# One fp32 product per batch and tile for the attention output, in place of three products of high and low parts

## The diff under test

The parts avh and avl of the weighted values and the parts of W_out are not made any more; W_out is kept whole in w_out. A u tile is four products of fp32 operands. Only wh and wl of the other two weights remain. The buffer avh, which the head also used for staging, is now named staged. Because the low part's subtraction no longer orders GpSimd behind the reading of vv, the gather of the ends waits for the u products of the chunk before it.

```diff
-        avh, avl = sb("avh", [P, CB, E], F32R), sb("avl", [P, CB, E], F32R)
-        wh, wl = sb("wh", [P, 3, D], F32R), sb("wl", [P, 3, D], F32R)
+        staged = sb("staged", [P, CB, E], F32R)
+        wh, wl = sb("wh", [P, 2, D], F32R), sb("wl", [P, 2, D], F32R)
+        w_out = sb("w_out", [P, D])
...
 def gather_ends(cc):                                   # GpSimd
                 if cc == 0:
                     pool.wait_ge(tv_free, 1)
+                else:
+                    pool.wait_ge(u2_ready, ET * cc)
...
 def body(c, attend):                                   # GpSimd
-                if attend:
-                    for p in range(2):
-                        pool.wait_ge(av_hi, 2 * (c - 1) + p + 1)
-                        pool.tensor_tensor(avl[:, 2 * p:2 * p + 2, :], vv[:, 2 * p:2 * p + 2, :],
-                                           avh[:, 2 * p:2 * p + 2, :].bitcast(F32), ALU.subtract).then_inc(av_lo, 1)
...
 # ScalarE: in the chunks ahead of the copies of s, in the tail ahead of u_hi
-            def av_copy(cc, p):
-                act.wait_ge(av_ready, 2 * cc + p + 1)
-                act.activation(avh[:, 2 * p:2 * p + 2, :], vv[:, 2 * p:2 * p + 2, :], ACT.Copy).then_inc(av_hi, 1)
...
-                    act.activation(wh[:, :, :].rearrange("p i e -> p (i e)"), att[0][:, 0:3 * D], ACT.Copy).then_inc(w_hi, 1)
+                    act.activation(wh[:, :, :].rearrange("p i e -> p (i e)"), att[0][:, 0:2 * D], ACT.Copy).then_inc(w_hi, 1)
+                    act.activation(w_out[:, :], att[0][:, 2 * D:3 * D], ACT.Copy).then_inc(w_hi, 1)
...
 def u_tile(cc, t):                                     # TensorE
                 for b in range(CB):
                     if t == 0:
-                        pe.wait_ge(av_lo, 2 * cc + b // 2 + 1)
-                    mm = accumulate(att[t][:, b * D:(b + 1) * D], passes(avh[:, b, es], avl[:, b, es], wh[:, 2, :], wl[:, 2, :]))
+                        pe.wait_ge(av_ready, 2 * cc + b // 2 + 1)
+                    mm = pe.matmul(att[t][:, b * D:(b + 1) * D], vv[:, b, es], w_out[:, :], start=True, stop=True)
                 mm.then_inc(u2_ready, 1)
...
 def edge_index():                                      # VectorE
-                dve.wait_ge(w_hi, 1)
-                dve.tensor_tensor(wl[:, :, :].rearrange("p i e -> p (i e)"), att[0][:, 0:3 * D],
+                dve.wait_ge(w_hi, 2)
+                dve.tensor_tensor(wl[:, :, :].rearrange("p i e -> p (i e)"), att[0][:, 0:2 * D],
...
 def tail(cc):                                          # VectorE
-                for p in range(2):
-                    dve.wait_ge(av_hi, 2 * cc + p + 1)
-                    dve.tensor_tensor(avl[:, 2 * p:2 * p + 2, :], vv[:, 2 * p:2 * p + 2, :],
-                                      avh[:, 2 * p:2 * p + 2, :].bitcast(F32), ALU.subtract).then_inc(av_lo, 1)
```

More of the change, by code:

```diff
@@ L168, in graph_kernel @@
         u012 = sb("u012", [P, NT, 2 * BABY])
-        staged = avh
         urows, c_cols, c_rows = r2[:, 0, :], bias[:, 0, :], bias[:, 1, :]
@@ L241, in graph_kernel @@
         attn_ready = sem("attn_ready")
-        head_ready, av_ready, av_hi, av_lo = sem("head_ready"), sem("av_ready"), sem("av_hi"), sem("av_lo")
+        head_ready, av_ready = sem("head_ready"), sem("av_ready")
         u2_ready, u2_hi, u2_lo = sem("u2_ready"), sem("u2_hi"), sem("u2_lo")
@@ L682, in body @@
                 y_copy(c, 3, 1)
-                if attend:
-                    for p in range(2):
-                        av_copy(c - 1, p)
                 for t in range(NT):
@@ L703, in tail @@
                     normalise(1, cc - 1, t, r2)
-                for p in range(2):
-                    av_copy(cc, p)
                 for t in range(ET):
```

## The program it belongs to

```python
def _L1_gnn_ref(H, W_lin, W_val, a, W_out, A0, src, dst):
    Xq = (H @ W_lin.T).reshape(bt, n, h, dh)
    Xv = (H @ W_val.T).reshape(bt, n, h, dh)
    ...
    attn = ex / denom[src]                       # softmax over the edges of one source
    Vt = Xv[:, dst].transpose(1, 0, 2, 3)
    Y = jax.ops.segment_sum(attn[..., None] * Vt, src, num_segments=n)
    Y = Y.transpose(1, 0, 2, 3).reshape(bt, n, d)
    return Y @ W_out.T

x = _layernorm(x + _L0_gnn_ref(x, adj, ...), axis=-1)
x = _layernorm(x + _L1_gnn_ref(x, W_lin, W_val, a, W_out, adj, src, dst), axis=-1)
```

## The kernel as it stood

| | |
|---|---|
| time, median of 3 (lowest to highest) | 402.57 us (402.38 to 402.58) |
| the profiled execution, its time | 402.46 us |
| its span | 400.6 us |
| TensorE matmul busy | 380.4 us (95%) |
| VectorE / ScalarE / GpSimd busy | 252.9 / 146.1 / 115.8 us |
| TensorE in the chain that ended last | 83% of the span |
| mean granted clock of TensorE | 0.995 of full speed |

### One profiled run, no edit

The page is one execution under the profiler, slowest core; times in us unless marked ns, Lnnn a source line. Parts: engine busy times, 40 slices in busy tenths (PEclk is TensorE's granted clock), DMA queues, the critical chain, the costliest instruction groups (busy, mean ns, idle before and its releaser), DMA issues.

```text
span 400.6 us, 5421 instructions
## 1 busy us (share of the span) xinstructions
PE 380.4 (95%) x1954; PEld 328.6 (82%) x1954; DVE 252.9 (63%) x733; ACT 146.1 (36%) x317; POOL 115.8 (29%) x139
## 2 busy tenths in 40 slices
PE   4999999999999999999999999999999999988990
PEld 3778898899888988998889989888899898865670
DVE  6888847355595353866566439656664486667876
ACT  3321322241206233214062762231536722245453
POOL 3601040030014500051666400417573001083114
PEclk9999999999999999999999999999999999999997
DMA  7200000300002400600544105215431130141015
GB/s 218 51 2 0 0 2 0 108 0 2 0 0 80 132 2 0 185 26 26 102 114 128 52 26 153 85 54 79 132 106 52 54 105 2 52 79 27 4 52 158
DMA packets 26943, 24.54 MB, mean 61 GB/s; under 512 B 2978, under 2 KB 20260, under 8 KB 26916
## 3 DMA queue, kind: packets, MB, share of 16 engines
q1 hardware_dynamic: 23348, 17.90, 14.3%
q0 software_dynamic: 2752, 6.29, 7.6%
q10 hardware_dynamic: 816, 0.00, 0.1%
HBM read 15.28 MB, written 8.91 MB: 60 GB/s over the span
## 4 chain that ended last, share of the span: by engine, by line
PE 83%; DVE 7%; issue 3%; POOL 3%; ACT 2%; DMA 1%; SPq 0%; DVEq 0%; POOLq 0%
PE yps L723 25%; PE left L791 22%; PE left L813 16%; PE att L723 6%; PE yps L756 6%; PE att L779 2%; PE att L820 1%; POOL rstd L496 1%; POOL r L439 1%; PE yps L735 1%; DMA r<-in_adj_dram 1%; DVE tv L1276 1%; DVE st L1292 1%; DVE xraw L1329 1%; DVE y2l L1343 0%
## 5 line engine op out<-in xcount | busy, mean ns | idle before, releaser
L723 PE MATMUL yps<-rh,kth 128*128 128x384 f32 x192 | 65.1, 339 | 0.0
L723 PE MATMUL yps<-rh,ktl 128*128 128x384 f32 x192 | 64.3, 335 | 0.0
L723 PE MATMUL yps<-rl,kth 128*128 128x384 f32 x192 | 64.2, 334 | 0.0
L1234 DVE TENSOR_TENSOR ktl<-left,kth 128x512 fp32r<-128x512 f32 x32 | 22.0, 688 | 39.0 <-ACT kth L545 38.9
L1242 DVE TENSOR_TENSOR y2l<-yps,y2h 128x256 fp32r<-128x256 f32 x32 | 13.6, 424 | 49.3 <-ACT y L569 49.1
L568 ACT ACTIVATE y2h<-yps 128x256 fp32r<-128x256 f32 x32 | 12.3, 385 | 75.5 <-PE yps L723 75.5
L401 POOL CAST xh<-xraw 128x512 fp32r<-128x512 f32 x15 | 9.7, 643 | 94.8 <-DVE attn L1371 55.0
L723 PEld LDWEIGHTS yps<-rh,kth 128*128 128x128 f32 x192 | 36.1, 188 | 0.5 <-issue 0.2
L723 PEld LDWEIGHTS yps<-rl,kth 128*128 128x128 f32 x192 | 36.1, 188 | 0.3
L723 PEld LDWEIGHTS yps<-rh,ktl 128*128 128x128 f32 x192 | 36.0, 188 | 0.0
L553 ACT ACTIVATE y<-y,shift,rstd 128x128 f32<-128x128 f32 x48 | 19.5, 483 | 35.8 <-POOL shift L417 26.8
(11 more groups left out here) (301 smaller groups left out, 908.1 us busy)
## 6 DMA issues: line engine op xcount, KB each, us to landing
xraw<-in_x_dram SPq DMA_DIRECT2D x16, 256.0 KB, 4.1
x_rows<-y SPq DMA_DIRECT2D x12, 256.0 KB, 2.0
r<-x_rows SPq DMA_DIRECT2D x3, 1024.0 KB, 5.7
out_dram<-r SPq DMA_DIRECT2D x12, 256.0 KB, 2.3
u_rows_d<-tv SPq DMA_DIRECT2D x6, 256.0 KB, 2.1
r<-in_adj_dram SPq DMA_DIRECT2D x4, 256.0 KB, 4.1
out_dram<-xraw SPq DMA_DIRECT2D x4, 256.0 KB, 2.6
r<-u_rows_d,small POOLq DMA_INDIRECT x12, 5.2
```

The source lines that it names most:

```text
L723: mm = pe.matmul(out_ap, l, r, start=(i == 0), stop=(i == len(todo) - 1))
L1234: dve.tensor_tensor(ktl[:, b % 2, j, :], left[(j - 1) % 2][:, :], kth[:, b % 2, j, :].bitcast(F32), ALU.subtract).then_inc(left_free, 1)
```

## Timing with the edit

The edit saved 1.0% of the run time.

The changed kernel takes 398.71 us (median of 5, 398.55 to 400.33) against 402.58 us beside it on the chip. The ratio is 0.9895, with a 95% interval from 0.9872 to 0.9918: 3.9 us less.

The account below looks back on a forecast made before the run. The prediction took TensorE to bound the stretch where the change acts. From 402.6 us it took 2.9 us for the chunks and 1.0 us for the tail, giving 398.7 us; it predicted 398.6 us, range 397.5 to 399.8 us.

Parts of the forecast that it names:

- A u tile falls by 0.49 us: TensorE, each u tile: four fp32 products priced like the bias products, 0.80 us, in place of twelve products at 1.29 us.
- The copies and subtractions were hidden in the chunks, and their removal gives nothing there: Middle chunks: no TensorE product waits for ScalarE's copy or GpSimd's subtraction, so removing them gains nothing there.
- Six tiles, 2.9 us, all on the path: Three chunks with successors: six u tiles in TensorE's unbroken sequence save 0.49 us each, 2.9 us, all on the path.
- The tail gains 0.54 us by the wait and 0.49 us by the shorter tile: Tail, first u tile: TensorE's 0.54 us idling for the low part goes and the tile ends 0.49 us sooner; 1.0 us.
- The extra copy of W_out in the head is hidden: Head of the kernel: the added copy of W_out was claimed to be hidden.
- The way it could have gone slower: u tiles: fp32 products take about 1.6 us a tile, costing 6 x 0.31 us, 404.2 us in all; slower given 0.03.

## Review

### Why the prediction came out at the right time, with two terms that did not hold

The main cause is TensorE's time on the six u tiles in the chunks, 0.48 us less on each, with no parts left beside them to take its place: 2.5 us of the 3.9. The other 1.2 us is the tail, where both the wait for the parts and the length of the tile were exposed. With the fp32 products in the chunks alone the kernel took 400.15 us in place of 402.6. With the parts of the weighted values not made but twelve products a tile kept it took 401.65 us, nearly all of that gain in the tail; from there the fp32 products alone bring it to 398.71. In the trace with the fp32 products in the tail alone, the stretch from the filler to the copy of u shrank from 3.70 to 2.48 us, though the times of that kernel scattered too much (401.08 to 403.31 us) to settle it by themselves. The remaining 0.15 us or so of the two profiled executions lies at 9 us, before anything that the change makes different: a copy on ScalarE in the head starts at 9.46 us before and at 9.31 us after.

- **A u tile falls by 0.49 us: right.** It was priced by four fp32 products of the same shape that the kernel already had, 0.80 us. The tiles measured 0.81 us against 1.29 us. At 128 columns both kinds of product step by 0.10 to 0.11 us an instruction; an fp32 product shows as two instructions and the three products of parts as three, so twelve became eight. Products of parts with 512 columns step by 0.23 us, so those with 128 cost nearly twice their share of the columns, and three of them (0.32 us) cost more than one fp32 product (0.20 us). What sets the 0.11 us was not tested. The Trainium skill, "FP8 and Floating Point Precision", section "TensorE Precision Notes", gives true FP32 as four passes through the array. Four passes of 128 columns at the price of one of 512 would be 0.23 us, an estimate from that count; the measured 0.20 us does not speak against it.

- **The copies and subtractions were hidden in the chunks, and their removal gives nothing there: right for the removal by itself, incomplete beside the shorter tile.** With twelve products kept and no parts made at all, the gather at the tail's start moved by 0.14 us, against 2.64 us in the changed kernel. GpSimd shed about 7 us of work in that run and nothing came of it in the chunks. But the parts were hidden by 0.06 us only: in the kernel before, the copy of the high part stood ahead of the copies of s on ScalarE, and through it the bank for the fourth s tile came free at 184.35 us, where TensorE started that tile at 184.41. With the parts still made and the u tile ahead of it 0.48 us shorter, TensorE would have waited some 0.4 us for that bank in each of three chunks (an estimate from these rows; no run kept the parts beside fp32 products in the chunks). So the 2.5 us need both halves of the change, and how much of it the shorter tile would give without the other half stays open.

- **Six tiles, 2.9 us, all on the path: wrong in "all".** TensorE did get 2.91 us ahead at its first output tile of the tail, 0.14 us of it from the head, but only 2.64 us arrived at the gather of u, from which the tail's chain runs. The prediction read TensorE's unbroken queue as the whole path. Beside it runs a second path almost as long: the u tile, its copy on ScalarE (queued behind the fourth copy of s), the store, GpSimd's gather, and the layer norm's scale queued behind that gather. The sixth u tile stands at the end of the chunk, and its shortening does not help a copy that waits for the fourth copy of s. Where that tile starts, TensorE was 2.42 us ahead (345.35 us before, 342.93 after). The rest of the gather's lead came with the parts gone: VectorE's add of the fourth s tile, from which the two copies follow, came 0.37 us after that start before and 0.20 us now (345.72 and 343.13), and 0.19 us after it with twelve products and no parts. By the same second path 0.16 us was handed back early in the third chunk: the gather and what hangs on it came 0.87 us earlier while TensorE came 1.14 us earlier, and TensorE then waited for its bank, as the order of the program has it. When the copy of u was put ahead of that of s, this wait vanished, but an output tile waited 0.2 us for s and the time stayed at 398.85 us: so the two paths lie close together.

- **The tail gains 0.54 us by the wait and 0.49 us by the shorter tile: low by 0.2 us.** It gained 1.21 us. The term that failed is the wait: the page's idle time of 0.54 us was taken for all that comes free. With the parts gone, the first u product follows the filler in its step, 1.40 us after the first filler product in place of 2.10 us, and the tile no longer pays the start from idle. With the parts gone but twelve products kept, the stretch from filler to copy fell from 3.70 to 2.88 us, so the wait was worth 0.82 us; the fp32 products took off the last 0.39 us, 0.1 us less than the 0.49 us of the forecast.

- **The extra copy of W_out in the head is hidden: right.** The bias products, which come after it, start 0.14 us earlier than before, as that copy at 9 us already did.

- **The way it could have gone slower**, fp32 products at 1.6 us a tile with these operands, did not occur: 0.81 us.

The two misses, 0.3 to 0.4 us too much from the chunks and 0.2 us too little from the tail, nearly cancelled. That the forecast of 398.6 us lies within 0.1 us of the measured 398.71 us is luck; that it lies in the range is not, as the tile was priced rightly.

### What to carry to other kernels

Price a new form by the same form elsewhere in the trace: at 128 columns here the time followed the instructions shown, eight in place of twelve. When the bounding engine gains, follow the result that leaves it (copy, store, gather) to where it comes back: the gain that arrives is that of the slower of the two paths. Before calling work hidden, read by how much: the parts had 0.06 us to spare, which the shorter tile would have used up. An idle time printed before an instruction can be less than what comes free when its wait goes (0.54 us printed here, 0.82 us gained); compare the start with the last unaffected instruction instead.

### What was not expected of the hardware

In the kernel before VectorE was slower while GpSimd subtracted: its pair of scans took 2.07 us and its subtraction of s 1.37 us in each chunk's attention, against 1.26 and 0.67 us in the changed kernel. With twelve products kept and no parts made it was 1.26 and 0.67 us as well, so it is GpSimd's subtraction, or the copy that feeds it, that cost VectorE this time. VectorE makes no parts itself in the chunks, yet its busy time fell there by this.

In the tail of the changed kernel, TensorE's products with pick fell to half speed for a while: a window of the trace (us, busy times and counts, granted clock, DMA share, GB/s),

```profile
357.00:362.00 5.00, 5.00 (x15) 3.95 (x16) 4.32 (x18) 3.62 (x8) 2.57 (x4) 0.66 0.02 3
```

has a granted clock of 0.66 of full speed on average, and the products step by 0.43 us there (357.86, 358.29, 358.71) in place of 0.23: the lower level, 1.2 GHz in place of 2.4. In the kernel before the same stage ran at the full clock. The idle time of TensorE just ahead of it was 2.12 us, and 1.83 us in the kernel before, because TensorE came to the tail further ahead of the others than it had. The length of this idle time does not settle it: with the fp32 products in the tail alone it was 1.81 us, and the products with pick fell to steps of 0.43 us there too (363.60, 364.02, 364.45). In the changed kernel the fall cost next to nothing: the copy that follows these products started 2.60 us earlier than before (364.86 against 367.46), and the gather ahead of them 2.64 us. Why the clock fell in some of these kernels and not in others was not tested.
